# Six expert tiles taken from the first 24 row tiles and run while the last rows are routed

## The diff under test

The adjacency stage works out six full tiles (`EARLY`) from the counts of the first six quads (24 row tiles) in row tile 29, loads their lists in row tile 30 and gathers their rows into the space of the weight split. Every engine then interleaves those tiles with the routing of the last rows, in one fixed order each, with one PSUM bank for all early transpositions and one for all early second layers. The split chunks come one row tile earlier from row tile 4 on. Experts 4 to 7 are loaded ahead of the last rows' store and of the later lists. The other 33 tiles leave out what the early ones took.

```diff
+EARLY = 6
+EQ = NQ - 2
...
-        xg = [region(SUB * 2 * D, F16).rearrange("p (s d) -> p s d", s=SUB) for _ in range(2)]
...
+        xg = [stage_h[:, b, :].rearrange("p (s d) -> p s d", s=SUB) for b in range(2)]
...
-        zero = sb("zero", [P, D])
+        zero = num[:, 0, 0:D]
...
+        early_yp = PS[:, 5, :]
+        early_xT = PS[:, 7, :].bitcast(F16)
...
+        def chunks_of(t):
+
+            return [t] if t < 4 else [4, 5] if t == 4 else [t + 1] if t < NT - 1 else []
...
+                if e >= 4:
+                    sp.wait_ge(w_in[e % 2], W_LOADED * (e // 2 + e % 2))
                 for half in range(2):
-                    if not (e == HE and half == 0):
-                        sp.wait_ge(w_in, W_LOADED * e + 16 * half)
                     part = slice(half * EW // 2, (half + 1) * EW // 2)
-                    sp.dma_start(W[:, e, part], w_split[:, e - HE, part]).then_inc(w_in, 16)
...
+                if t == NT - 2:
+                    sp.wait_ge(tiles_ready, 2)
+                    sp.wait_ge(table_put, 16 * (8 * EQ + 1))
+                    for j in range(EARLY):
+                        load_list(j // 2, j % 2)
+            for b in range(2):
+                sp.wait_ge(w_in[b], W_LOADED * (b + 1))
             sp.wait_ge(low_ready, 2 * NT)
             load_expert(HE)
             load_expert(HE + 1)
-
-            def load_list(m, b):
-
-                j = 2 * m + b
...
+            sp.wait_ge(acc_done, NT)
+            sp.wait_ge(u_ready, 2 * NT)
+            for e in range(HE + 2, E):
+                load_expert(e)
             store_rows(NPAIR - 1)
-            sp.wait_ge(tiles_ready, 2)
+            sp.wait_ge(tiles_ready, 4)
             sp.wait_ge(table_put, 16 * (8 * NQ + 1))
-            load_list(0, 0)
-            load_list(0, 1)
-            with sp.Fori(1, LAST) as m:
+            with sp.Fori(EARLY // 2, LAST) as m:
                 load_list(m, 0)
                 load_list(m, 1)
             load_list(LAST, 0)
-            sp.wait_ge(acc_done, NT)
...
+                if isinstance(j, int) and j < 2:
+                    pool.wait_ge(rows_out, 32 * 2 * EQ)
+                    pool.wait_ge(wsplit_out[b], 32 * (E - HE) * NCH // 2)
+                if isinstance(j, int) and j == EARLY:
                     pool.wait_ge(rows_out, 32 * NPAIR)
                     pool.wait_ge(pads_out, 16 * 2 * SUB)
+                early = isinstance(j, int) and j < EARLY
                 for s in range(SUB):
-                    pool.indirect_dma_start(xg[b][:, s, :], None, xn_rows,
+                    pool.indirect_dma_start(xg[b][:, s, :], None, xn_rows[0:EQ * 4 * P, :] if early else xn_rows,
...
+            gather(0, 0)
+            gather(0, 1)
+            scatter(EQ)
+            gather(1, 0)
+            gather(1, 1)
+            put(0, 0)
+            gather(2, 0)
+            scatter(EQ + 1)
+            gather(2, 1)
+            put(0, 1)
+            step(3)
+            with pool.Fori(4, LAST) as m:
...
             x_parts(0, 0)
+            var_root(NPAIR - 1)
             hidden(0, 0)
+            rows_high(NPAIR - 1)
+            copy_turned(NPAIR - 1)
             x_parts(0, 1)
-            with act.Fori(0, LAST - 1) as m:
+            hidden(0, 1)
+            exps(NQ - 1)
+            x_parts(1, 0)
+            hidden(1, 0)
+            x_parts(1, 1)
+            hidden(1, 1)
+            x_parts(2, 0)
+            hidden(2, 0)
+            x_parts(2, 1)
+            act.wait_ge(tiles_ready, 4)
+            with act.Fori(2, LAST - 1) as m:
                 hidden(m, 1)
...
+            def early_tiles():
+
+                then(dve.tensor_tensor(nt_f[:, :], count[:, :], base[:, :], ALU.subtract))
+                then(dve.tensor_copy(nt_i[:, :], nt_f[:, :]))
+                then(dve.tensor_scalar(nt_i[:, :], nt_i[:, :], TT.bit_length() - 1, None, ALU.arith_shift_right))
+                then(dve.tensor_copy(scan[0][:, 4:4 + E], nt_i[:, :]))
+                then(dve.tensor_scalar(jump[:, :], scan[0][:, 4:4 + E], -float(TT), float(EROWS), ALU.mult, ALU.add))
+                run_ends()
+                then(dve.tensor_scalar(until[:, 4:4 + E], ends, float(EARLY), None, ALU.min))
+                then(dve.tensor_tensor(taken[:, 0:E], until[:, 4:4 + E], until[:, 3:3 + E], ALU.subtract))
+                then(dve.tensor_scalar(jump0[:, :], taken[:, 1:E + 1], float(TT), float(EROWS), ALU.mult, ALU.add))
+                then(dve.tensor_scalar(row0[:, :], ti[:, :], float(TT), None, ALU.mult))
+                find_tiles(slice(0, EARLY), EARLY, early_past[:, :, :], early_jump[:, :, :], row0)
...
+            def late_tiles():
+
+                then(dve.tensor_tensor(nt_f[:, :], count[:, :], base[:, :], ALU.subtract))
+                then(dve.tensor_scalar(nt_i[:, :], nt_f[:, :], 1.0, TT - 1.0, ALU.max, ALU.add))
+                then(dve.tensor_scalar(nt_i[:, :], nt_i[:, :], TT.bit_length() - 1, None, ALU.arith_shift_right))
+                then(dve.tensor_copy(nt_f[:, :], nt_i[:, :]))
+                then(dve.tensor_tensor(scan[0][:, 4:4 + E], nt_f[:, :], taken[:, 0:E], ALU.subtract))
+                then(dve.scalar_tensor_tensor(jump[:, :], nt_f[:, :], -float(TT), jump0[:, :], ALU.mult, ALU.add))
+                run_ends()
+                find_tiles(slice(EARLY, TILES), TILES - EARLY, past, pj, row0)
...
+                for c in chunks_of(t):
+                    weight_low(c)
+                if t == NT - 3:
+                    early_tiles()
+                if t == NT - 1:
+                    tokens(0, 0)
+                    tokens(0, 1)
...
             residual(NT - 1)
             variances(NPAIR - 1)
             list_places(NQ - 2)
+            tokens(1, 0)
             norm_rows(NPAIR - 1)
+            h_parts(0, 0)
+            tokens(1, 1)
             rows_low(NPAIR - 1)
             less_max(NQ - 1)
+            h_parts(0, 1)
             first_choice(NQ - 1)
+            outputs(0, 0)
             second_choice(NQ - 1)
+            tokens(2, 0)
+            h_parts(1, 0)
             list_places(NQ - 1)
-
-
-
...
+            late_tiles()
+            tokens(2, 1)
+            outputs(0, 1)
+            h_parts(1, 1)
+            outputs(1, 0)
+            h_parts(2, 0)
+            outputs(1, 1)
+            tokens(3, 0)
+            h_parts(2, 1)
+            outputs(2, 0)
+            tokens(3, 1)
+            with dve.Fori(3, LAST - 1) as m:
...
+                wait(pe, w_in[0], W_LOADED * (e // 2) + W_LOADED)
+                wait(pe, w_in[1], W_LOADED * ((e + 1) // 2) + W_LOADED)
                 wait(pe, xs_ready, j + 1)
                 for q in range(4):
+                    if isinstance(j, int) and j == 0:
+                        pe.wait_ge(*((num_ready, NT - 1 + q) if q < 2 else (mask_sums_ready, NT - 3 + q)))
+                    if q == 2 and between:
+                        between()
...
-            pe.wait_ge(listed_in[0], 16)
-            warm(10)
             x_turn(0, 0)
-            for m in range(2):
-                step(m, 0)
-                step(m, 1)
-            with pe.Fori(2, LAST) as m:
+            ranks(NQ - 2)
+            hidden(0, 0)
+            turn(NPAIR - 1)
+            x_turn(0, 1)
+            hidden(0, 1, between=lambda: router(NPAIR - 1, 1, NQ - 1))
+            x_turn(1, 0)
+            second(0, 0)
+            hidden(1, 0)
+            ranks(NQ - 1)
+            x_turn(1, 1)
+            second(0, 1)
+            step(1, 1)
+            step(2, 0)
+            step(2, 1)
+            pe.wait_ge(tiles_ready, 4)
+            with pe.Fori(3, LAST) as m:
```

More of the change, by code:

```diff
@@ L184, in moe_gnn_kernel @@
         nt_f = sb("nt_f", [P, E])
-        end = sb("end", [P, E])
+        scan = [sb(f"scan{b}", [P, 4 + E]) for b in range(2)]
+        until = sb("until", [P, 4 + E])
+        taken = sb("taken", [P, E + 1])
+        jump0 = sb("jump0", [P, E])
         jump = sb("jump", [P, E])
+        early_past = sb("early_past", [1, EARLY, E])
+        early_jump = sb("early_jump", [1, EARLY, E])
+        row0 = sb("row0", [1, TILES])
         ti = sb("ti", [1, TILES])
-        past, pj = (a[0:1, 0:TILES * E].rearrange("p (t e) -> p t e", e=E) for a in (
+        past, pj = (a[0:1, 0:(TILES - EARLY) * E].rearrange("p (t e) -> p t e", e=E) for a in (
             num[:, :, :].rearrange("p u d -> p (u d)"), mask_sums[:, :, :].rearrange("p u d -> p (u d)")))
@@ L205, in moe_gnn_kernel @@
         spread = PS[:, 5, 0:P]
+        early_yp = PS[:, 5, :]
+        early_xT = PS[:, 7, :].bitcast(F16)
         logits = PS[:, 6, 0:4 * E].rearrange("p (u e) -> p u e", u=4)
-        rank = PS[:, 7, 0:4 * E]
+        rank = PS[:, 6, 4 * E:8 * E]
         rank_u = rank.rearrange("p (u e) -> p u e", u=4)
-        total = PS[:, 7, 4 * E:5 * E]
+        total = PS[:, 6, 8 * E:9 * E]
         h1 = [PS[:, q, :] for q in range(4)]
@@ L223, in moe_gnn_kernel @@
         pads_out = sem("pads_out")
-        w_in = sem("w_in")
```

(163 more changed lines are left out.)

40 lines of the change are left out of this document (2 added, 38 removed).

## The computation

```python
def _layernorm(x, axis=-1, eps=1e-05):
    m = jnp.mean(x, axis=axis, keepdims=True)
    v = jnp.var(x, axis=axis, keepdims=True)
    return (x - m) / jnp.sqrt(v + eps)
...
    def _L0_gnn_ref(cur, incidence_m):
...
        mask = incidence_m > 0
        head = jax.lax.stop_gradient(mask.astype(incidence_m.dtype))
        head = head / jnp.maximum(jnp.sqrt(jnp.sum(head * head, axis=-1, keepdims=True)), EPS)
        inc = incidence_m + head
        edge_fea = inc @ cur
        edge_degree = jnp.sum(inc, axis=-1, keepdims=True)
        return edge_fea / edge_degree

    def _L0_ffn_ref(x, router_w, w1_all, b1_all, w2_all, b2_all):
...
        router_probs = jax.nn.softmax(x_flat @ router_w.T, axis=-1)
        expert_weights, expert_indices = jax.lax.top_k(router_probs, K)   # K = 2 of E = 8
        expert_weights = expert_weights / (jnp.sum(expert_weights, axis=-1, keepdims=True) + 1e-09)
        h = jax.nn.relu(jnp.einsum('lc,efc->lef', x_flat, w1_all) + b1_all[None])
        out_all = jnp.einsum('lef,ecf->lec', h, w2_all) + b2_all[None]
        out_sel = jnp.take_along_axis(out_all, expert_indices[:, :, None], axis=1)
        final = jnp.sum(out_sel * expert_weights[:, :, None], axis=1)
...
    x = x + _L0_gnn_ref(_layernorm(x, axis=-1), adj)          # x 4096 x 256, adj 4096 x 4096
    x = x + _L0_ffn_ref(_layernorm(x, axis=-1)[None], ...)[0]  # 8 experts, 256 -> 1024 -> 256
    return x
```

## The kernel as it stood

| what | value |
| --- | --- |
| time, median of 3 runs | 1027.25 us (1026.92 to 1029.54) |
| the profiled execution's own time | 1024.96 us |
| its span | 1023.2 us |
| TensorE (PE) busy | 921.2 us, 90% of the span |
| VectorE (DVE) busy | 739.4 us, 72% |
| ScalarE (ACT) busy | 625.5 us, 61% |
| GpSimd (POOL) busy | 304.0 us, 30% |
| table scatter, line 456, mean of one | 1404 ns |
| expert load of 1024 KB, issue to landing | 5.2 us |

### Profiler output for the unedited kernel

The page is one execution under the profiler, slowest core; times in us unless marked ns, Lnnn a source line. Parts: engine busy times, 40 slices in busy tenths (PEclk is TensorE's granted clock), DMA queues, the critical chain, the costliest instruction groups (busy, mean ns, idle before and its releaser), DMA issues.

```text
span 1023.2 us, 25128 instructions
## 1 busy us (share of the span) xinstructions
PE 921.2 (90%) x8462; PEld 814.1 (80%) x8463; DVE 739.4 (72%) x1507; ACT 625.5 (61%) x834; POOL 304.0 (30%) x239
## 2 busy tenths in 40 slices
PE   0799999999999999999981499999999999999994
PEld 0478888888888888888871388889889999889983
DVE  5889889899998989989893255566556566565552
ACT  4799898898888898898830244334344344344340
POOL 1000003104040130403105334454544554554533
PEclk9899999999999999999995799999999999999997
DMA  9545645867767876776626126722222322222222
GB/s 342 206 144 206 215 155 199 268 228 200 251 191 249 276 182 246 213 246 224 195 103 133 45 39 164 250 55 46 51 46 46 51 46 46 46 51 46 52 40 26
DMA packets 63448, 148.88 MB, mean 146 GB/s; under 512 B 13872, under 2 KB 40752, under 8 KB 53552
## 3 DMA queue, kind: packets, MB, share of 16 engines
q1 hardware_dynamic: 46304, 127.54, 38.6%
q0 software_dynamic: 17104, 20.85, 11.8%
HBM read 116.25 MB, written 32.11 MB: 145 GB/s over the span
## 4 chain that ended last, share of the span: by engine, by line
PE 82%; DMA 5%; DVE 4%; issue 4%; ACT 4%; POOL 1%; SPq 0%; POOLq 0%; ACTq 0%; DVEq 0%
PE PS L1041 10%; PE PS L1060 10%; PE PS L1071 10%; PE PS L1053 8%; PE PS L1177 7%; PE PS L1179 7%; PE PS L1178 7%; PE PS L1206 7%; PE PS L1208 6%; PE PS L1207 6%; DMA W<-w_split 2%; PE PS L1190 2%; PE PS L1099 1%; DMA W<-adj_u 1%; DMA out<-stage,dest 1%
## 5 line engine op out<-in xcount | busy, mean ns | idle before, releaser
L656 ACT ACTIVATE R<-PS,b 128x256 f32<-128x256 f32 x312 | 130.8, 470 | 254.1 <-PE PS L1179 254.1
L486 POOL DMA_INDIRECT out<-stage,dest x78 | 133.2, 1707 | 204.9 <-DMA out<-stage,dest 106.5
L456 POOL DMA_INDIRECT table<-entry,slots x64 | 89.9, 1404 | 311.4 <-DVE slots L862 294.3
L1177 PE MATMUL PS<-R,W 128*128 128x256 f16 x624 | 170.1, 273 | 3.0 <-issue 1.6
L1206 PE MATMUL PS<-W,R 128*128 x624 | 170.1, 273 | 0.7 <-issue 0.7
L1178 PE MATMUL PS<-R,W 128*128 128x256 f16 x624 | 170.1, 273 | 0.0
L1208 PE MATMUL PS<-W,R 128*128 x624 | 170.1, 273 | 0.0
L1179 PE MATMUL PS<-R,W 128*128 128x256 f16 x624 | 170.1, 273 | 0.0
L1207 PE MATMUL PS<-W,R 128*128 x624 | 170.1, 273 | 0.0
L740 DVE SCALAR_TENSOR_TENSOR W<-W 128x2048 f16<-128x2048 f32 x64 | 146.0, 2285 | 5.8 <-ACT W L547 5.7
L1041 PE MATMUL PS<-R,W 128*128 128x257 f16 x1024 | 121.7, 278 | 8.2 <-ACT R L523 5.8
(11 more groups left out here) (136 smaller groups left out, 1331.7 us busy)
## 6 DMA issues: line engine op xcount, KB each, us to landing
W<-adj_u SPq DMA_DIRECT2D x64, 1024.0 KB, 7.5
stage<-w_all SPq DMA_DIRECT2D x32, 512.0 KB, 4.5
W<-w_split SPq DMA_DIRECT2D x12, 1024.0 KB, 5.2
w_split<-stage_h SPq DMA_DIRECT2D x24, 256.0 KB, 2.7
w_split<-stage_l SPq DMA_DIRECT2D x24, 256.0 KB, 3.0
W<-x SPq DMA_DIRECT2D x4, 1024.0 KB, 10.5
x1t<-x SPq DMA_DIRECT2D x16, 256.0 KB, 2.7
xn_rows<-xnt_hl SPq DMA_DIRECT2D x16, 256.0 KB, 7.1
```

Of the source, the lines that this page charges most:

```text
L486: pool.indirect_dma_start(out, bass.IndirectOffsetOnAxis(dest[b][:, s:s + 1], 0), y_out[b][:, s, :], None, compute_op=ALU.add).then_inc(y_ ...
L1177: pe.matmul(o, w1h, x_high, start=(c == 0), stop=False)
```

## Forecast, written ahead of the run

The prediction took a 46 us TensorE hole, with one serial chain in it, ahead of an expert stage bound by TensorE (10.93 us per tile). Filling it less 16 us of costs gains 30: 1027 - 30 = 997 us, between 985 and 1010.

## On the chip

The edit saved 1.5% of the run time.

The changed kernel took 1013.88 us (median of four runs, 1013.11 to 1016.07), beside 1028.39 us for the kernel before. The ratio is 0.9849, with a 95% interval of 0.9801 to 0.9897. So the side was right, but the time lies above the range of 985 to 1010 us. The profiled execution took 1013.56 us, beside 1024.96 us of before.

A forecast was written before the change was run, and what follows sets the result against it.

The forecast's parts named there:

- TensorE's hole: Between adjacency and expert stages: TensorE idles 46 us, which the six early tiles' 65.6 us of matmuls can cover.
- Added VectorE steps: Row tile 29: about 20 more small VectorE steps of some 0.2 us, 4 us of work, 3 us on the path.
- Entry into tile 0: Ahead of the first early tile: a gather (2.8 us to land), a transposition and a copy cost 6 us.
- Tile 2's gather behind eight scatters: GpSimd's order: the second pair's gather waits behind the seventh quad's eight scatters, 8 x 1.3 us, costing 5 us.
- The seventh tile: After the early tiles: its list stands behind all expert loads and the last scatter, costing 2 us.
- The rival: Seventh tile: loads and GpSimd's order starve gathers and lists, the 46 us hole reopens, about 1032 us; chance of slower 0.04.

## Review

### Why the forecast had the side right and the size wrong

Tiles are counted from 0, so the early tiles are 0 to 5 and the seventh tile is tile 6. The seam is the stretch from TensorE's last adjacency matmuls to the steady expert tiles. Times inside it are from the profiled executions.

**Main cause of the gain: TensorE's hole was filled.** Before, its last adjacency matmul ended at 533.0 us and the first expert matmul began at 579.4 us. Afterwards these times were 537.3 and 543.4 us: 6.1 us in place of 46.4.

**Main cause of the missing half: GpSimd's one order could not feed the early tiles.** In the seam it has 16 table scatters of about 1.3 us beside two gathers and two scatter-adds per tile, and a scatter-add waits for the one before to land. TensorE waited five times for gathered rows, 19.2 us in all. With two gathers issued earlier and the last eight scatters left out, those waits fell to 6.6 us and the kernel took 998.4 us in place of 1013.9, about the forecast 997. That kernel leaves the last 512 rows out of the table, so it shows where the time went, and is not a version to use. What failed is the order and not GpSimd's time alone: it stood idle for 16.9 us ahead of tile 0's scatter-add, which is ahead of tile 4's gather, while TensorE, which had yet to finish tile 0, waited for tile 2's rows. At tile 2 a slow landing beside the expert loads had its share.

**The account.** The fill gained 46.4 - 6.1 us, and the later end of the adjacency stage took 4.3 of them. From the first expert matmul to the transposition of tile 8 the kernel then took 102.6 us where it had taken 79.5: 23.1 us given back, so tile 8 came 12.8 us earlier than before (646.0 against 658.9 us). Waits were 18.3 of these 102.6 us, and 2.4 us before. The other 7.2 us are longer TensorE work: the routing's matmuls, now among the tiles, and matmuls at the lower clock (1.2 GHz) behind the waits; the two were not measured apart.

**The terms of the forecast.**

- Added VectorE steps, put at 3 us: the adjacency stage ended 4.3 us later. The last pass began 2.6 us later than before, with a wait of 2.3 us for VectorE, and ran 5.33 us instead of 3.67 at a granted clock that had fallen to 0.50. The longer pass itself cost nothing: in the run with the loads behind the lists it took 3.67 us, and TensorE then stood 5.97 us instead of 3.74 for tile 0's gather. The later beginning is 0.8 to 4.4 us over the nine kernels that are alike up to there, so the size was right as far as it can be told. But the forecast took VectorE's 9.89 busy us of 10 from a wrong stretch (510 to 520 us): the steps ran from 499.9 to 503.7 us, and from 500 to 510 us VectorE had been busy for 8.41.
- Entry into tile 0, put at 6 us: 6.1 us.
- Tile 2's gather behind eight scatters, put at 5 us: a wait of 7.5 us, the clock behind it not counted. The reason was incomplete. With the loads of experts 4 to 7 moved out of the seam the gather landed in 3.0 to 3.5 us instead of 11.5 and the wait was gone; with the gather ahead of the scatters it was gone too, the loads untouched (1006.0 us). It took both. The forecast had priced the order and left out the slow landing. By the Trainium skill, page "DMA: Bandwidth & Descriptors", section "Queues, rings and completion order", each DMA engine takes turns among the queues packet by packet; the longer landing beside the loads agrees in direction, and that section gives no size for it.
- The seventh tile, put at 2 us for its list behind loads and scatters: this is the step that failed. Its list was issued at 601.8 us, but its gather only at 615.9, behind three tiles' scatter-adds. TensorE stood 5.7 us there, and 1.2 and 1.1 us at the tiles beside it, and went on at the lower clock. With that gather put ahead of one tile's scatter-adds, its list no earlier, the kernel took 1007.5 us. The forecast priced the list and not the gather behind it, and never added up GpSimd's order as a whole.
- The lower clock behind each new wait and the routing's matmuls among the tiles had no term: 7.2 us together.

**How the single cures add up.** In the total they hardly do. With tile 6's gather earlier the kernel took 1007.5 us in place of 1013.9, with tile 2's 1006.0 and with both 1005.5; a 4.3 us wait had come up at tile 5, whose gather stood behind the last scatters. But the executions reach the seam at different times (the last adjacency pass starts between 530.2 and 533.8 us in nine kernels that are alike up to there; no run shows why). From the start of that pass to tile 8's transposition it looks otherwise:

| kernel | us | saved |
| --- | --- | --- |
| the changed kernel | 114.1 | |
| tile 6's gather earlier | 108.8 | 5.3 |
| tile 2's gather earlier | 108.0 | 6.1 |
| both | 104.4 | 9.6 |
| both, and the last scatters left out | 99.0 | 15.1 |
| experts 4 to 7 loaded behind the lists | 107.5 | 6.6 |

Most of each saving stays; a part comes back as a wait at another tile. Loading experts 4 to 7 behind the lists took the wait at tile 2 away and then lost 7.5 us behind tile 8, where the loads met later scatter-adds: 1014.3 us. It left tile 6's wait as it was, 6.2 us. Held only until tile 3's gather had landed, the loads cost 5.7 us at tile 4: 1009.4 us. So the burst was free at none of the three places, since GpSimd waits for its scatter-adds.

**The rival.** The forecast's rival, that the whole 46 us would open again ahead of the seventh tile, was wrong in size; its mechanism, starved gathers, was the right one and cost about half of the gain.

What stays open: whether an order exists that reaches 998 us with all the work in. With both gathers earlier GpSimd still stood idle for 9.6 us ahead of tile 0's scatter-add, which suggests room; a scatter-add placed later was not tried. Nor is it shown what the earlier lists of tile 6 and the later ones were worth in the run that leaves the last scatters out.

### What to carry to other kernels

When work is pulled forward to fill an engine's hole, add up the whole sequence of the engine that feeds it. Here GpSimd took 39.8 us from tile 0's scatter-add to the issue of tile 6's gather, with the landing still to come, and TensorE was ready for tile 6 after 38.3. Look also at what stands at the head of that sequence: a scatter-add that has to wait for a result held up the gathers behind it. When a wait goes, watch tile by tile where a part of it comes back, and measure a cure between two points inside the stretch that it changes as well as by the total. The place of a burst of loads has to be judged by the scatter-adds it meets as well as by the gathers.

### What the runs showed that was not expected

- The same 32 matmuls of the last adjacency pass, behind the same wait of 2.3 us for VectorE, took 5.33 us in the profiled execution of the changed kernel and 3.67 us in that of the kernel with the loads behind the lists. Up to that wait the two kernels are alike, so a short wait can cost the granted clock or not. Of the nine executions with the change, all with a wait of 2.3 us there, five ran these matmuls in 5.33 us and four in 3.67.
- Tile 2's gather landed in 3.0 to 3.5 us with the loads of experts 4 to 7 out of the seam, and in 11.51 us with them there. Yet while it was under way, from 555 to 565 us, the DMA engines moved only 187 and 174 GB/s in the two slices, at shares of 1.16 and 0.81: they were taken up by something that moved few bytes. Whether these were scatters that the loads had held up was not tried.
- From 535 to 545 us the loads moved 401 to 428 GB/s. By the Trainium skill, page "DMA: Bandwidth & Descriptors", section "Specifications", the fabric's ceiling is 435 GB/s; the trace stays below it, with the DMA engines' share at 1.0 there.
- A wait that the profile put down to an expert load was ScalarE's order; the same 2.21 us in a run without that load showed it.
